# Replacing loads and TensorE fills of left factors by VectorE shuffles, and contracting two chunks in pairs, in an eight-core CIN kernel

## What was changed

- Left factors. The bf16 splitting of x and the selection matmuls (fill) go. Nine units (A 0 to 3, B 0 to 2, C 0 and 3) are made by VectorE: stream_shuffle copies partition t of each group of 32 partitions of x_rep to the whole group, one instruction of 128 x 256 for a tile, 36 in all. x_rep now holds features shifted by 16 on its upper 64 partitions. Seven units (B 3, C 1 and 2, D 0 to 3) are still loaded with replication.
- Loads. ScalarE's queue stores chunks B and C and loads their x_rep; SyncE's queue loads left1 of B (new) and C, stores D, and places left1 and x_rep of D among the bulk loads. The weights W2 are loaded before the gathers of A are done; small loads are merged into larger ones.
- Contraction. Before, each tile of one chunk was two matmuls of 128 columns, one on each half of the output partitions. Layers 2 and 3 of the chunks, but for (2, A) and (3, D), now take one matmul of 256 columns a tile, and tiles of two chunks alternate, one chunk on each half of the output partitions.
- Products. VectorE makes 25 units (some as two halves) besides the 4 tiles of A, GpSimd 10, in a new order; z has 10 and 5 slots in place of 4 and 3. Four right factors that VectorE copied to SBUF are handled by ScalarE.
- Warm-ups: 7 float32 matmuls of 512 columns at the start in place of 33 in bf16, 2 more after layer 1 of A, and 3 before the tower as before.

```diff
+    unit(1, C_, 0), unit(2, A_, 1), unit(2, B_, 0), unit(2, A_, 3), unit(2, C_, 1), unit(2, B_, 2), unit(2, B_, 1),
+    unit(3, A_, 2), unit(3, A_, 1), unit(2, B_, 3), unit(2, D_, 3), unit(2, D_, 2), unit(3, A_, 3), unit(2, D_, 1),
+    unit(3, B_, 3), unit(3, A_, 0), unit(3, C_, 2), (2, D_, 0, 2), (2, D_, 2, 2), (3, C_, 4, 2), (3, C_, 6, 2),
+    unit(3, C_, 0), unit(3, B_, 0), unit(3, D_, 0), unit(3, D_, 2), unit(3, D_, 3), unit(3, D_, 1)]
 POOL_PRODUCTS = [
-    unit(2, B_, 0), unit(2, B_, 1), unit(2, B_, 3), unit(3, A_, 2), unit(3, A_, 3), unit(3, B_, 2), unit(3, B_, 3),
-    unit(3, C_, 0), unit(3, C_, 1), unit(3, C_, 2), unit(3, D_, 2), unit(3, D_, 3)]
+    unit(1, B_, 0), unit(2, A_, 2), unit(2, A_, 0), unit(2, C_, 0), unit(1, D_, 0), unit(2, C_, 2), unit(2, C_, 3),
+    unit(3, B_, 1), unit(3, C_, 3), unit(3, B_, 2)]
...
-DVE_SLOTS, POOL_SLOTS = 4, 3
-
-
-FILLED = [unit(2, A_, 0), unit(2, A_, 1), unit(2, A_, 2), unit(2, A_, 3), unit(2, B_, 2)]
-FILL_BANK = {FILLED[0]: 2, FILLED[1]: 0, FILLED[2]: 2, FILLED[3]: 0, FILLED[4]: 2}
...
-RIGHT_BANK = {(0, C_): 7, (2, A_): 1, (1, C_): 0, (2, B_): 2, (0, D_): 3, (1, D_): 1, (2, C_): 0, (2, D_): 1}
-IN_SBUF = [(1, A_), (1, B_)]
-KEPT = [(2, A_), (2, B_), (2, C_), (2, D_)]
-SUMS12 = [(1, A_), (1, B_), (2, A_), (1, C_), (2, B_), (1, D_), (2, C_), (2, D_)]
-TOWER1_BANKS = (0, 2, 3, 4)
-TOWER2_BANK, TOWER3_BANK = 7, 6
-WARM_UPS = (33, 3)
-
-
-def build(nc, places, table, group_turn, sel, w0a, w0b, w1, w2, ctx_t, wt1, wt2, wt3, pairs, bias1, bias2, x_dram, out):
+DVE_SLOTS, POOL_SLOTS = 10, 5
+
+
+SHUFFLED = [unit(2, A_, 1), unit(2, A_, 3), unit(2, A_, 2), unit(2, A_, 0), unit(2, B_, 0), unit(2, B_, 1), unit(2, B_, 2), unit(2, C_, 0), unit(2, C_, 3)]
+
+
+BY_HALVES = [(1, A_), (1, B_), (1, C_), (1, D_), (2, A_), (3, D_)]
+
+
+FIRST_BANK = {A_: 0, B_: 1, C_: 2, D_: 3}
+ACC_BANK = {(2, A_): 4, (3, D_): FIRST_BANK[D_], (3, A_): 5, (2, B_): 5, (2, C_): 6, (3, B_): 6, (3, C_): 7, (2, D_): 7}
...
+WARM_UPS = (7, 2, 3)
...
-        idle = sb("idle", [P, BANK], BF16)
+        idle = sb("idle", [P, BANK])
...
+        def store(eng, c):
+
+            eng.wait_ge(s_gathered[c], 16 * CHUNK_GATHERS)
+            for k in range(2):
+                by_group = x_dram[c, k * M:(k + 1) * M, :].rearrange("m (g n) -> g m n", g=GROUPS)
+                eng.dma_start(by_group, x4[c][:]).then_inc(s_stored[c], 16)
+
+        def load_rep(eng, c):
+
+            eng.wait_ge(s_stored[c], 16 * 2)
+            for q in range(GROUPS):
+                first = q // 2 * T2
+                eng.dma_start(x_rep[c][q * M:(q + 1) * M, :], x_dram[c, first:first + M, :]).then_inc(s_xrep[c], 16)
...
-            sp.dma_start(group_turn_sb[:], group_turn).then_inc(s_group_turn, 16)
-            sp.dma_start(w0_sb[:], w0a).then_inc(s_w0, 16)
-            sp.dma_start(w0b_sb[:], w0b).then_inc(s_w0, 16)
-            sp.dma_start(sel_sb[:], sel).then_inc(s_sel, 16)
+            sp.dma_start(early_sb[:], early).then_inc(s_early, 16)
+            sp.dma_start(w2_sb[:], w2).then_inc(s_w[2], 16)
             sp.wait_ge(s_gathered[A_], 16 * CHUNK_GATHERS)
             sp.dma_start(w1_sb[:], w1).then_inc(s_w[1], 16)
-            store(B_, 1)
-            load(B_, 0)
-            load(B_, 1)
-            sp.dma_start(w2_sb[:], w2).then_inc(s_w[2], 16)
-            store(C_, 2)
-            load_rep(C_)
+            load_left1(B_)
             load_left1(C_)
+            store(sp, D_)
+            load(C_, 1)
+            load_left1(D_)
             load(B_, 3)
-            store(D_, 2)
-            for u in range(UNITS):
-                load(C_, u)
-            load_rep(D_)
-            load_left1(D_)
-            for u in range(UNITS):
-                load(D_, u)
-            sp.dma_start(wt1a_sb[:], wt1[0:P, :]).then_inc(s_wt, 16)
-            sp.dma_start(wt1b_sb[:], wt1[P:, :]).then_inc(s_wt, 16)
+            load_rep(sp, D_)
+            load(D_, 3)
+            load(C_, 2)
+            load(D_, 2)
+            load(D_, 1)
+            load(D_, 0)
+            sp.dma_start(tower_sb[:], tower).then_inc(s_wt, 16)
+            sp.dma_start(wt1b_sb[:], wt1b).then_inc(s_wt, 16)
             sp.dma_start(sums3_ctx[H:, :], ctx_t).then_inc(s_wt, 16)
...
+                if layer == 1:
+                    wait_x_rep(pool, c)
+                    pool.wait_ge(s_left1[c], 16 * GROUPS)
+                    left, right = left1[c][:], x_rep[c][:]
+                else:
+                    wait_kept(pool, layer - 1, c)
+                    wait_x_bc(pool, x)
+                    left, right = x_bc[c][:, tiles(x), :], xk[layer - 1, c][:]
...
+            store(act, B_)
+            load_rep(act, B_)
+            store(act, C_)
+            load_rep(act, C_)
+            x_to_psum(C_)
             square(B_)
-            split_high(B_)
-            copy_fill(unit(2, A_, 0))
-            split_middle(B_)
-            copy_fill(unit(2, A_, 1))
+            evacuate(1, A_)
+            copy_kept(1, A_)
+            square(C_)
             evacuate(1, B_)
-            copy_fill(unit(2, A_, 2))
-            x_to_psum(C_, (s_z, product(unit(1, B_, 0))))
-            square(C_)
-            copy_fill(unit(2, A_, 3))
-            evacuate(2, A_, (s_copy, copied(unit(2, A_, 3))))
-            evacuate(1, C_, (s_copy, copied(unit(2, A_, 3))))
-            copy_fill(unit(2, B_, 2))
+            evacuate(1, C_)
+            copy_kept(1, C_)
...
+            def shuffle(x):
+                c = x[1]
+                assert SHUFFLED[len(spread_now)] == x
+                spread_now.append(x)
+                wait_x_rep(dve, c)
+                for t in range(x[2], x[2] + x[3]):
+                    nc.vector.stream_shuffle(x_bc[c][:, t, :], x_rep[c][:], [t] * M).then_inc(s_shuffled[c], 1)
...
+            shuffle(unit(2, A_, 1))
+            shuffle(unit(2, A_, 3))
+            shuffle(unit(2, A_, 2))
+            shuffle(unit(2, A_, 0))
+            shuffle(unit(2, B_, 0))
+            shuffle(unit(2, B_, 1))
+            shuffle(unit(2, B_, 2))
+            shuffle(unit(2, C_, 0))
+            multiply(unit(1, C_, 0))
+            multiply(unit(2, A_, 1))
+            multiply(unit(2, B_, 0))
+            multiply(unit(2, A_, 3))
             sum_dims(1, A_)
+            multiply(unit(2, C_, 1))
+            sum_dims(1, C_)
+            multiply(unit(2, B_, 2))
+            shuffle(unit(2, C_, 3))
+            multiply(unit(2, B_, 1))
+            multiply(unit(3, A_, 2))
+            multiply(unit(3, A_, 1))
+            multiply(unit(2, B_, 3))
             sum_dims(1, B_)
+            multiply(unit(2, D_, 3))
+            multiply(unit(2, D_, 2))
+            multiply(unit(3, A_, 3))
+            sum_dims(2, A_)
+            multiply(unit(2, D_, 1))
+            multiply(unit(3, B_, 3))
             multiply(unit(3, A_, 0))
+            multiply(unit(3, C_, 2))
+            multiply((2, D_, 0, 2))
+            multiply((2, D_, 2, 2))
+            sum_dims(1, D_)
+            multiply((3, C_, 4, 2))
+            multiply((3, C_, 6, 2))
+            multiply(unit(3, C_, 0))
             multiply(unit(3, B_, 0))
+            multiply(unit(3, D_, 0))
+            multiply(unit(3, D_, 2))
+            sum_dims(2, D_)
             sum_dims(2, B_)
             sum_dims(2, C_)
+            multiply(unit(3, D_, 3))
+            multiply(unit(3, D_, 1))
...
             def contract(layer, c, w, z_tile, first, last):
+                if (layer, c) not in BY_HALVES:
+                    return nc.tensor.matmul(acc(layer, c, 0), w, z_tile, start=first, stop=last)
                 for h in range(2):
                     mm = nc.tensor.matmul(acc(layer, c, h), w, z_tile[:, half(h)], start=first, stop=last)
                 return mm
...
+            def accumulate(*units):
+                if units[0] == group(3, D_)[0]:
+                    wait_unread(pe, *TAKES_OVER[3, D_])
+                for x in units:
+                    for j in range(x[3]):
+                        contract_tile(x, j)
+
+            def accumulate_pair(lower, upper):
+
+                lower = [(x, j) for x in lower for j in range(x[3])]
+                upper = [(x, j) for x in upper for j in range(x[3])]
+                for k in range(UNIT):
+                    contract_tile(*lower[k])
+                    contract_tile(*upper[k])
...
+            accumulate(*FIRST_TILES)
+            keep_warm(WARM_UPS[1], banks[:, TURN_BANK, :])
             start_layer1(B_)
+            accumulate(unit(1, B_, 0))
+            start_layer1(C_)
+            accumulate(unit(1, C_, 0))
             pe.wait_ge(s_w[1], 16)
             accumulate(unit(2, A_, 1))
             accumulate(unit(2, A_, 2))
             accumulate(unit(2, A_, 3))
+            accumulate(unit(2, A_, 0))
+            accumulate_pair([unit(2, C_, 1)], [unit(2, B_, 0)])
+            accumulate_pair([unit(2, C_, 0)], [unit(2, B_, 2)])
+            start_layer1(D_)
+            accumulate(unit(1, D_, 0))
```

(215 more changed lines are left out.)

277 lines of the change are left out of this document (69 added, 208 removed).

## The computation

```python
e = stack([tbl_f[ids[:, f]] for f in range(32)], axis=1)      # (512, 32, 16): 32 gathered features of 16 dims
x0 = xk = e
for W in (W0, W1, W2):                                        # (32, 32, 64), (32, 64, 64), (32, 64, 64)
    xk = relu(einsum('bmd,bhd,mhk->bkd', x0, xk, W))
    outs.append(sum(xk, axis=2))
h = concatenate([concatenate(outs, axis=1), dense_ctx], axis=1)   # (512, 192 + 16)
h = maximum(h @ W_top1 + b_top1, 0)                           # 208 -> 512
h = maximum(h @ W_top2 + b_top2, 0)                           # 512 -> 256
y = h @ W_top3                                                # 256 -> 1
```

## The kernel as it stood

| what | value |
|---|---|
| time, median of 3 runs | 87.64 us (87.56 to 88.64) |
| profiled execution | 87.98 us |
| its slowest core (core 4), span | 86.2 us |
| spans of the 8 cores | 81.2 to 86.2 us |
| busy in the span: PE, VectorE, ScalarE, GpSimd | 61.3, 39.8, 21.2, 44.5 us |
| moved by the hardware DMA queue | 10.38 MB |
| mean granted TensorE clock, slowest core | 0.881 |

### Its profile

The page is one execution under the profiler, slowest core; times in us unless marked ns, Lnnn a source line. Parts: engine busy times, 40 slices in busy tenths (PEclk is TensorE's granted clock), DMA queues, the critical chain, the costliest instruction groups (busy, mean ns, idle before and its releaser), DMA issues.

```text
span 86.2 us, 1959 instructions; the slowest of 8 cores (81.2 to 86.2 us)
## 1 busy us (share of the span) xinstructions
PE 61.3 (71%) x706; PEld 48.4 (56%) x706; DVE 39.8 (46%) x61; ACT 21.2 (25%) x59; POOL 44.5 (52%) x33
## 2 busy tenths in 40 slices
PE   0999999699991000099989913089937994999881
PEld 0333466386780000089979901099927993998460
DVE  2002017788890000048994560597953937901340
ACT  3300015259270000434270005207220024010120
POOL 0177877777869910002999000064884499980000
PEclk9999999999999555555799996558999999999999
DMA  0883055116998119859999999999961000000000
GB/s 2 176 217 93 8 103 152 8 23 131 114 251 260 35 10 220 160 150 278 228 243 233 223 204 232 243 243 230 227 178 40 11 0 0 8 0 0 0 8 0
DMA packets 6186, 10.65 MB, mean 124 GB/s; under 512 B 2031, under 2 KB 3952, under 8 KB 6176
## 3 DMA queue, kind: packets, MB, share of 16 engines
q1 hardware_dynamic: 5664, 10.38, 53.5%
q0 software_dynamic: 512, 0.13, 1.9%
HBM read 10.35 MB, written 0.16 MB: 122 GB/s over the span
## 4 chain that ended last, share of the span: by engine, by line
DMA 36%; PE 25%; POOL 13%; issue 10%; SPq 7%; DVE 4%; ACT 1%; DVEq 0%; ACTq 0%; POOLq 0%
PE banks L640 21%; DMA left<-x_dram 14%; DMA x_dram<-x 13%; POOL x L338 12%; DMA x<-table_dram,rows 6%; SPq L284 3%; DVE z L498 3%; DMA places_sb<-places_dram 3%; PE banks L675 2%; SPq L271 1%; SPq L275 1%; SPq L291 1%; PE banks L755 1%; PE banks L670 1%; ACT banks L387 1%
## 5 line engine op out<-in xcount | busy, mean ns | idle before, releaser
L348 POOL TENSOR_TENSOR zp<-x_bc,xk 128x1024 f32<-128x1024 f32 x12 | 28.1, 2363 | 24.0 <-DMA x_bc<-x_dram 10.5
L640 PE MATMUL banks<-z,w_sb 128*64 128x128 f32 x384 | 27.7, 296 | 5.7 <-DVE z L498 3.9
L640 PEld LDWEIGHTS banks<-z,w_sb 128*64 128x64 f32 x384 | 24.1, 150 | 8.3 <-issue 7.9
L498 DVE TENSOR_TENSOR z<-x_bc,banks 128x1024 f32<-128x1024 f32 x15 | 17.8, 1216 | 5.2 <-PE banks L640 3.1
L338 POOL DMA_INDIRECT x<-table_dram,rows x16 | 15.9, 997 | 5.5 <-issue 4.6
L640 PE MATMUL banks<-zp,w_sb 128*64 128x128 f32 x192 | 13.5, 285 | 0.0
L613 PE MATMUL banks<-idle 128*128 128x512 bf16 x36 | 11.0, 474 | 1.9 <-DVE idle L529 1.9
L640 PE MATMUL banks<-squares,w_sb 32*64 32x128 f32 x16 | 2.2, 364 | 13.7 <-ACT squares L367 13.7
L640 PEld LDWEIGHTS banks<-zp,w_sb 128*64 128x64 f32 x192 | 11.9, 145 | 0.2 <-issue 0.2
L498 DVE TENSOR_TENSOR z<-left,banks 128x1024 f32<-128x1024 f32 x2 | 2.4, 1221 | 16.1 <-DMA left<-x_dram 16.1
L387 ACT ACTIVATE banks<-banks 64x128 f32<-64x128 f32 x24 | 6.0, 249 | 15.7 <-PE banks L640 15.3
(11 more groups left out here) (43 smaller groups left out, 33.3 us busy)
## 6 DMA issues: line engine op xcount, KB each, us to landing
x_bc<-x_dram SPq DMA_DIRECT2D x22, 256.0 KB, 9.1
w_sb<-w_dram SPq DMA_DIRECT2D x2, 512.0 KB, 6.4
left<-x_dram SPq DMA_DIRECT2D x8, 128.0 KB, 7.3
wt_sb<-wt_dram SPq DMA_DIRECT2D x1, 512.0 KB
sel_sb<-sel_dram SPq DMA_DIRECT2D x1, 384.0 KB, 5.4
group_turn_sb<-group_turn_dram SPq DMA_DIRECT2D x1, 322.0 KB, 4.0
x<-table_dram,rows POOLq DMA_INDIRECT x16, 3.0
x_rep<-x_dram SPq DMA_DIRECT2D x2, 128.0 KB
```

The source lines that it names most:

```text
L348: nc.gpsimd.tensor_tensor(z_slot(x), x_bc[c][:, tiles(x), :], xk[layer - 1, c][:].unsqueeze(1).broadcast_to([P, UNIT, CH]), ALU.mult).then ...
L498: nc.vector.tensor_tensor(z_slot(x), left, right.unsqueeze(1).broadcast_to([P, x[3], CH]), ALU.mult).then_inc(s_z, 1)
L640: mm = nc.tensor.matmul(acc(layer, c, h), w, z_tile[:, half(h)], start=first, stop=last)
```

## Forecast, written ahead of the run

Loads bound the middle before; afterwards VectorE's dense work from 33 us to near 72.5 us, TensorE's two more units (1.8 us) and a 5.7 us tail give a span near 80 us, plus 1.4 us: 81.0 us, range 76.5 to 86.0.

## On the chip

New time over old: 0.933, so faster.

The changed kernel takes 82.12 us (median of 10 runs, 81.80 to 82.65), against 87.94 us for the kernel before in the same runs. The ratio is 0.933, with a 95% interval of 0.929 to 0.937. The profiled execution has spans of 78.8 to 80.7 us; the rows are those of its slowest core, core 5.

A forecast was written before the change was run, and what follows sets the result against it.

The forecast's parts named there:

- Loads bound the middle, and bytes off the queue free it: In the middle, VectorE waited 12.23 and 3.84 us for left factors behind bulk loads; dropping 2.6 MB saves about 8 us.
- D's left factors some 15 us earlier: Layer 1 left factors of D, with replicas placed ahead of the remaining loads, were expected some 15 us earlier.
- The end is no longer set by loads: At the kernel's end, loads were expected to stop setting the finish, with 2.6 MB off the queue and replicas first.
- Shuffles at 0.36 us each, mostly in idle time: VectorE's 36 shuffles were put at 0.36 us each, 13 us, most of them in what was idle time.
- Dense work from 33 us, when x_rep of C is in: Dense start: C stored at most 1 us before the earlier 29.9 us, plus some 4 us for its replica, gives 33 us.
- VectorE sets the dense stage, and it ends at 72.5 us: From 33 us VectorE has units 30.5 us, sums 4.5 us, last shuffles 1.4 us and waits 3 us, ending near 72.5 us.
- Pairing gives nothing on the path: In TensorE's contractions, pairing keeps the number of streamed columns and TensorE was already dense in 42 to 50 us: no gain.
- A tail of 5.7 us as before: After the last relu, the tail to the end was taken as 5.7 us, as in the kernel before.
- The last term, 1.4 us from span to time: Added to a span near 80 us to give the time: the 1.4 us between span and time of the kernel before.

## Review

### Why the prediction was right, and where its sum was off

The prediction was 81.0 us (76.5 to 86.0); 82.12 us was measured, 0.933 of before. The main cause of the gain is that VectorE's shuffles take bytes off the load queue: with five of the nine shuffled units loaded again, 2.63 MB more, the loads ended at 64 to 66 us instead of 54 to 56 us and the kernel took 92.4 us instead of 82.1 us; at the 253 GB/s of its full queue 2.63 MB are 10.4 us of transfer. Of the measured gain of 5.8 us nothing comes from the order of the loads by itself: the kernel before with the replicas of C and D ahead of the bulk took 88.1 us, as before; its waits for left1 went from 12.23 and 3.84 us to 8.71 us and nothing, and a wait of 8.89 us for x_bc appeared. What the deeper buffers of products, their new order, and the selection matmuls taken off TensorE add was not measured one by one. All of it stays in the kernel with five units loaded again, which is slower than the kernel before, so none of it gives the gain without the bytes.

- **Loads bound the middle, and bytes off the queue free it.** Right in the mechanism; the size was wrong. The prediction put the saving at 2.6 MB and about 8 us of queue time at 233 GB/s, but 2.6 MB at that rate are 11.2 us. The queues moved 10.65 MB before and 8.81 MB after, 1.84 MB less, which are 7.9 us: the 8 us was right and the 2.6 MB was not. Four units and the selections are 2.5 MB, and left1 and x_rep of B, which it named, put 0.66 MB back. The number was not a term of the sum. It also expected D's left factors some 15 us earlier. They had landed by 37.6 us, where VectorE got them at 54.90 us before, 17 us earlier; but the product of D also needs x_rep of D, which landed at 43.48 us, so it started at 43.68 us, 11.2 us earlier.
- **The end is no longer set by loads.** Only partly so. The DMA engines are idle after 58 us, but the chain of the slowest core runs through the load of x_rep of D, 8.03 us from issue to landing. With that load moved ahead of left1 of D the kernel took 81.3 us; the intervals of the two kernels overlap, so a gain is not shown.
- **Shuffles at 0.36 us each, mostly in idle time.** Right: they follow each other at 0.34 us, and 28 of the 36 run between 13.9 and 28.4 us, while VectorE would have waited. The Trainium skill, page "VectorE: DVE Perf Modes", section "The perf-mode tier table (the rule you actually need)", says that this operation exists only at the 1x rate, about 2,400 ns for 2,048 elements. An estimate from that page of the Trainium skill is 300 ns for 256 elements; the trace has 340 ns between starts, and that decides.
- **Dense work from 33 us, when x_rep of C is in.** It was in at 30.15 us on the slowest core, 2.9 us earlier. The prediction had taken only 1 us off the 29.9 us at which C was stored before. C was stored at 24.94 us: the second copy was issued at 21.49 us instead of 24.24 us and landed after 3.45 us instead of 5.69 us. The replica then took 5.2 us, where the sum had 4 us.
- **VectorE sets the dense stage, and it ends at 72.5 us.** In the main right. From the first product to the last VectorE has 33.2 to 33.6 us of work on every core, and with 5.2 us of TensorE's contractions left out the time fell by only about 1 us, to 80.7 us. But the waits were under-sized: 3 us in the sum, 4.9 us on the slowest core, whose chain runs 17.4 us through TensorE behind the late x_rep of D. The products made up for it, at some 1.13 us each from start to start where the sum had 1.22 us. With its sums VectorE was through at 70.9 us, 1.6 us early, as dense work started 2.9 us early and the four shuffles of C 0 ahead of the first product, 1.4 us, were not in the sum. The last relu started at 72.13 us, where the sum has it at 80.0 - 5.7 = 74.3 us.
- **Pairing gives nothing on the path.** Right by the trace: at the full clock a unit takes 0.87 us singly and 0.865 us in a pair. A run with the pairing undone was not made.
- **A tail of 5.7 us as before.** This step failed. From the last relu to the end there were 8.6 us. The tile that the warm-ups read became float32, and three of them also stand before the tower, with the sums ready 0.4 us before they begin; they took 2.84 us instead of 0.82 us. The description of the change has these three "as before", which holds for their number and not for their type, and the prediction had no term for them. With these three in bf16 again the tail took 6.5 us and the kernel 79.2 us. The remaining 0.8 us of the tail goes with TensorE's first tower matmuls, 1.4 us, which moved from ahead of the last unit of D to behind it; this is read from the rows and no run isolates it. By the Trainium skill, page "FP8 and Floating Point Precision", section "TensorE Precision Notes", true fp32 takes four passes through the array; the trace agrees in size, with 0.95 us a matmul of 512 columns in float32 and 0.27 us in bf16, 3.5 times as long.

So the closeness of 81.0 us is in part luck, as two errors cancel: the last relu came 2.2 us earlier than in the sum, and the tail was 2.9 us longer. The last term, 1.4 us from span to time, took a median and the span of another execution; in one and the same execution it was 1.8 us before and is 1.6 us now.

### What to carry to other kernels

When replicated loads saturate the queue, count their bytes before reordering them: here reordering alone only moved a wait from one factor to another, while making replicas on an engine that waits anyway kept the queue some 10 us shorter than loading them did. Price each edit of a shared tile at every place that reads it: the data type of a tile of zeros cost 2 us in a tail whose warm-ups were described as unchanged. And sum the loads that a change adds as carefully as those that it drops.

### What the runs showed of the hardware that was not expected

- A bulk load of the same core in flight goes with a slower small store. The store of C, 32 KB in two copies, took 3.3 to 3.8 us from its second issue to landing in the changed kernel, on the five cores whose chain shows it. It took 5.5 to 6.9 us on seven cores of the kernel with five units loaded again, where unit B 0 was in flight at that time. In the kernel before it varied between the cores, with 5.69 us on the slowest and 3.62 us on core 6.
- Two float32 warm-ups after layer 1 of A did not carry the clock over the gap that follows. TensorE idles for 14.4 us, the granted clock is 0.50 in 20 to 30 us, the 1.2 GHz level, and 0.71 in 30 to 42 us. A unit at 31.8 us took 1.98 us, one at 38.3 us 1.04 us.
